# Graph attention and gated experts on one core: next chunk's weights made between the sums, and gathers tied to expert slots

## The edit

Two parts. The weights of chunk c + 1 are made in pieces during chunk c: seven pieces on TensorE, six on VectorE and five on ScalarE, each put behind a fixed step of the chunk; only chunk 0 makes its weights ahead. The points at which VectorE takes a unit of the second graph's sort move with them. In the expert stage a gather of the second graph is issued only once TensorE has reached that gather's slot, with the 66 gathers of a chunk laid evenly over the 9.5 slots that end about 9.5 slots before their use.

```diff
-SORT_AT = (3, 8, 13, 18, 23)
+SORT_AT = (1, 7, 11, 16, 26)
 POINTS = len(SORT_AT)
+PE_WEIGHTS_AT = (2, 8, 13, 17, 19, 23, 25)
+DVE_WEIGHTS_AT = (5, 9, 14, 18, 20, 24)
+ACT_WEIGHTS_AT = (3, 14, 21, 23, 26)
...
+def gather_slot(c, j):
+
+    needed = (FIRST_AT + 1 + c * ITEMS) // 2
+    return max(0, needed - ITEMS + j * ITEMS // (2 * GC))
...
                 for j in range(GC):
                     q = c * GC + j
+                    slot = gather_slot(c, j)
+                    if slot and (j == 0 or slot > gather_slot(c, j - 1)):
+                        pool.wait_ge(hid_ready, 4 * slot)
                     pool.indirect_dma_start(GR[:, c % GATE_RING, j, :], None, gate_table,
...
+            def weight_step(c, k):            # ScalarE: five pieces of what stood ahead of a chunk
...
             for c in range(CHUNKS):
                 p = c % 2
-                act.wait_ge(scores_turned, c + 1)
-                act.activation(rings[p][:, :, D], ones_col.broadcast_to([P, C]), ACT.Identity).then_inc(ones_set, 1)
-                act.wait_ge(exp_ready, c + 1)
-                act.activation(EX, VM[:, 0, :], ACT.Exp).then_inc(exp_done, 1)
-                act.wait_ge(weights_turned, c + 1)
...
                     if q + AHEAD < GNN.steps:
                         distance(q + AHEAD)
+                    if j in ACT_WEIGHTS_AT and c < CHUNKS - 1:
+                        weight_step(c + 1, ACT_WEIGHTS_AT.index(j))
...
                         dve.scalar_tensor_tensor(target, target, falls[:, p, j:j + 1], ps[:, at:at + ROW],
                                                  ALU.mult, ALU.add).then_inc(added, 1)
+                        if j in DVE_WEIGHTS_AT and c < CHUNKS - 1:
+                            weight_step(c + 1, DVE_WEIGHTS_AT.index(j))
...
             for c in range(CHUNKS):
-                weights_of(c)
                 add_chunk(c)
-                if c < CHUNKS - 1:
-                    marks(c + 1)
...
+            def weight_step(c, k):            # TensorE: the same seven transposes
+
+                p = c % 2
+                if k == 0:
+                    if c:
+                        pe.wait_ge(falls_kept, c)
+                    pe.transpose(ps_marks, RV[:, c * C:(c + 1) * C], ident_bf[:, :]).then_inc(marks_turned, 1)
...
+                if k == 2:
+                    pe.wait_ge(resets_kept, c + 1)
+                    pe.wait_ge(rows_landed[p], 16 * C * (c // 2 + 1))
+                    pe.transpose(ps_scores, rings[p][:, :, D], ident[:, :]).then_inc(scores_turned, 1)
...
                     pe.matmul(ps[:, at:at + ROW], hot[:, q % HOTS, :], rings[p][:, j, :],
                               start=True, stop=True).then_inc(summed, 1)
-                    if j == 4 and c < CHUNKS - 1:
-                        pe.wait_ge(falls_kept, c + 1)
-                        turn_marks(c + 1)
+                    if j in PE_WEIGHTS_AT and c < CHUNKS - 1:
+                        weight_step(c + 1, PE_WEIGHTS_AT.index(j))
```

More of the change, by code:

```diff
@@ L719, in distance @@
                                bias=neg_rows[:, c % 2, j:j + 1]).then_inc(apart, 1)
+            def weight_step(c, k):
+                p = c % 2
+                if k == 0:
+                    rows_of(c)
+                if k == 1:
+                    act.wait_ge(scores_turned, c + 1)
+                    act.activation(rings[p][:, :, D], ones_col.broadcast_to([P, C]), ACT.Identity).then_inc(ones_set, 1)
+                if k == 2:
+                    act.wait_ge(exp_ready, c + 1)
+                    act.activation(EX, VM[:, 0, :], ACT.Exp).then_inc(exp_done, 1)
+                if k == 3:
+                    act.wait_ge(weights_turned, c + 1)
+                    act.copy(weights[:, p, 0, :], ps_weights[:, 0:C]).then_inc(weights_kept, 1)
+                    act.activation(weights[:, p, 1, :], ps_weights[:, 0:C], ACT.Identity,
+                                   scale=-1.0).then_inc(weights_kept, 1)
+                if k == 4:
+                    act.wait_ge(falls_turned, c + 1)
+                    act.activation(falls[:, p, :], ps_weights[:, C:2 * C], ACT.Identity, bias=1.0).then_inc(falls_kept, 1)
             act.wait_ge(marks_made, 1)
-            rows_of(0)
+            for k in range(len(ACT_WEIGHTS_AT)):
+                weight_step(0, k)
             for q in range(AHEAD):
@@ L726, in _ @@
                 p = c % 2
-                act.wait_ge(scores_turned, c + 1)
-                act.activation(rings[p][:, :, D], ones_col.broadcast_to([P, C]), ACT.Identity).then_inc(ones_set, 1)
-                act.wait_ge(exp_ready, c + 1)
-                act.activation(EX, VM[:, 0, :], ACT.Exp).then_inc(exp_done, 1)
-                act.wait_ge(weights_turned, c + 1)
-                act.copy(weights[:, p, 0, :], ps_weights[:, 0:C]).then_inc(weights_kept, 1)
-                act.activation(weights[:, p, 1, :], ps_weights[:, 0:C], ACT.Identity,
-                               scale=-1.0).then_inc(weights_kept, 1)
                 act.wait_ge(weights_kept, 2 * c + 2)
@@ L1194, in weights_of @@
                 v2, mm = VM[:, 0, :], VM[:, 1, :]
[L1195 to L1221, removed]
@@ L1222, in weights_of @@
-                dve.tensor_scalar(MF[:, edges], iota_row[0:C, :], brought[:, 2:3], fall, ALU.is_equal,
-                                  ALU.mult).then_inc(falls_ready, 1)
+                if k == 0:
+                    dve.wait_ge(marks_turned, c + 1)
+                    done.add(dve.tensor_scalar(brought[:, 2:3], ps_marks[:, 0:1], -1.0, None, ALU.add))
+                    link(dve.tensor_scalar(EB[:, 1:P + 1], ps_marks, 0.5, BIG, ALU.subtract, ALU.mult), taken)
+                    dve.tensor_tensor_scan(FSB[:, 1:P + 1], EB[:, 1:P + 1], EB[:, 1:P + 1], BIG, ALU.min,
+                                           ALU.min).then_inc(firsts_ready, 1)
@@ new lines, in weight_step @@
+                if k == 1:
+                    dve.wait_ge(resets_turned, c + 1)
+                    dve.tensor_copy(resets[:, :], ps_resets).then_inc(resets_kept, 1)
+                if k == 2:
+                    dve.wait_ge(scores_turned, c + 1)
+                    dve.wait_ge(firsts_ready, c + 1)
+                    done.add(dve.scalar_tensor_tensor(T1[:, edges], EB[:, edges], -1.0, ps_scores, ALU.mult, ALU.min))
+                    link(dve.tensor_tensor(v2[:, edges], ps_scores, EB[:, edges], ALU.min))
+                    done.add(dve.tensor_tensor_scan(AD[:, edges], EB[:, edges], T1[:, edges], -BIG, ALU.min, ALU.max))
+                    link(dve.tensor_tensor_scan(MF[:, edges], EB[:, edges], v2[:, edges], -BIG, ALU.min, ALU.max), lasts)
+                    done.add(dve.tensor_copy(chain[:, p, 0:1], chain[:, 1 - p, C:C + 1]))
+                    done.add(dve.memset(AD[:, 0:1], -BIG))
+                    done.add(dve.tensor_tensor_scan(mm[:, ::-1], EB[:, 1:P + 2][:, ::-1], MF[:, 0:P + 1][:, ::-1], -BIG,
+                                                    ALU.min, ALU.max))
@@ new lines, in weight_step @@
+                if k == 3:
+                    dve.wait_ge(resets_kept, c + 1)
+                    dve.wait_ge(dve_done, done.n)
+                    dve.wait_ge(lasts_turned, c + 1)
+                    dve.tensor_tensor_scan(chain[:, p, 1:C + 1], resets[:, :], ps_lasts, chain[:, p, 0:1],
+                                           ALU.min, ALU.max).then_inc(chain_ready, 1)
+                if k == 4:
+                    dve.wait_ge(chain_turned, c + 1)
+                    done.add(dve.tensor_copy(v2[:, 0:1], ps_chain[:, 1:2]))
+                    link(dve.tensor_copy(brought[:, 0:2], ps_chain))
+                    done.add(dve.scalar_tensor_tensor(AD[:, 0:P + 1], FSB[:, 0:P + 1], ca, AD[:, 0:P + 1], ALU.min, ALU.max))
+                    link(dve.scalar_tensor_tensor(mm, FSB[:, 0:P + 1], cm, mm, ALU.min, ALU.max))
+                    link(dve.tensor_tensor(VM, VM, AD[:, 0:P + 1].rearrange("p (o n) -> p o n", o=1).broadcast_to([C, 2, P + 1]), ALU.add))
+                    link(dve.scalar_tensor_tensor(VM, VM, 0.01, VM, ALU.mult, ALU.max))
+                    dve.tensor_tensor(v2, v2, mm, ALU.subtract).then_inc(exp_ready, 1)
@@ L1225, in add_chunk @@
+                if k == 5:
+                    dve.wait_ge(exp_done, c + 1)
+                    link(dve.tensor_scalar(fall, EX[:, 0:1], 1.0, None, ALU.subtract))
+                    dve.tensor_scalar(MF[:, edges], iota_row[0:C, :], brought[:, 2:3], fall, ALU.is_equal,
+                                      ALU.mult).then_inc(falls_ready, 1)
             def add_chunk(c):
@@ L1245, in add_chunk @@
                                                  ALU.mult, ALU.add).then_inc(added, 1)
+                        if j in DVE_WEIGHTS_AT and c < CHUNKS - 1:
+                            weight_step(c + 1, DVE_WEIGHTS_AT.index(j))
             taken, lasts = Tally(marks_taken), Tally(lasts_ready)
-            marks(0)
+            for k in range(len(DVE_WEIGHTS_AT)):
+                weight_step(0, k)
```

(33 more changed lines are left out.)

## What the kernel has to compute

```python
def gnn(features, indices, W_layer, b_layer, w_a1, b_a1, w_a2, b_a2):
    h = features @ W_layer.T + b_layer
    a1 = (h @ w_a1.T + b_a1)[:, 0]
    a2 = (h @ w_a2.T + b_a2)[:, 0]
    row, col = indices
    v = leaky_relu(a1[row] + a2[col], negative_slope=0.01)
    m = segment_max(v, row, num_segments=n)
    ev = exp(v - m[row])
    att = ev / segment_sum(ev, row, num_segments=n)[row]
    return segment_sum(att[:, None] * h[col], row, num_segments=n)

def ffn(x, W_gat, att_src, att_dst, ..., edge_index):
    h = (x_flat @ W_gat).reshape(M, HEADS, NUM_EXPERTS)
    e = leaky_relu(a_src[src] + a_dst[dst], negative_slope=0.2)
    ...                              # the same softmax and sum by dst, for 4 heads
    scores = layernorm(agg, ln_gamma, ln_beta).reshape(M, HEADS, NUM_EXPERTS).mean(1)
    topk_s, topk_i = top_k(scores, 2)
    w = softmax(topk_s, axis=-1)
    for ei in range(4):
        g = where(topk_i == ei, w, 0.0).sum(-1)
        out = out + g[..., None] * (gelu(x @ W1[ei] + b1[ei]) @ W2[ei] + b2[ei])

x = x + gnn(layernorm(x), edge_index, ...)
x = x + ffn(layernorm(x), ...)
```

## Where the time went without the edit

| | before |
|---|---|
| time, median of 3 runs | 5060.92 us (5057.89 to 5061.3) |
| span of the profiled execution (no separate time of its own is kept) | 6911.7 us |
| TensorE busy, share of the span | 3753.1 us, 54% |
| VectorE busy | 3168.5 us, 46% |
| ScalarE busy | 2519.0 us, 36% |
| GpSimd busy | 2930.0 us, 42% |
| mean granted TensorE clock | 0.727 |

### One profiled run, no edit

How to read it: one execution, slowest core, us unless ns; L and a number is a source line. 1 busy time by engine, 2 the same in 40 slices (tenths; PEclk the granted TensorE clock), 3 DMA queues, 4 the chain that set the end, 5 groups by cost and what they waited for, 6 DMA issues and landing times.

```text
span 6911.7 us, 57628 instructions
## 1 busy us (share of the span) xinstructions
PE 3753.1 (54%) x13909; PEld 2554.0 (37%) x13909; DVE 3168.5 (46%) x7238; ACT 2519.0 (36%) x6769; POOL 2930.0 (42%) x3037
## 2 busy tenths in 40 slices
PE   1433555555555555555557225555555545548987
PEld 1222222233323233223236114344444434436765
DVE  8887455555555555444446001223333222224557
ACT  1211444444444455444454002233233322224521
POOL 0002656566556576656531763333333444440001
PEclk9766677767666677666675557777777777778988
DMA  3113333333333333333336111111111111111138
GB/s 110 57 37 76 83 81 84 81 83 83 80 81 83 81 89 89 87 80 87 84 84 230 13 13 29 24 27 27 27 39 29 24 24 26 23 24 35 39 117 304
DMA packets 270277, 478.83 MB, mean 69 GB/s; under 512 B 78347, under 2 KB 174038, under 8 KB 264332
## 3 DMA queue, kind: packets, MB, share of 16 engines
q0 software_dynamic: 128928, 271.00, 16.5%
q1 hardware_dynamic: 141036, 204.30, 8.7%
HBM read 363.43 MB, written 111.63 MB: 69 GB/s over the span
## 4 chain that ended last, share of the span: by engine, by line
PE 37%; DVE 22%; issue 16%; another core or an unknown queue 15%; ACT 5%; DVEq 4%; POOL 0%; DMA 0%; SPq 0%; ACTq 0%; POOLq 0%
PE ps L1663 14%; PE ps L1717 8%; PE ps L1730 8%; DVE MEM L1244 4%; DVEq L1231 3%; ACT hot L739 2%; DVE MEM L908 2%; DVE MEM L910 2%; ACT hot L718 2%; DVE MEM L1421 2%; PE ps L1693 1%; DVE MEM L921 1%; DVE MEM L922 1%; PE ps L1781 1%
## 5 line engine op out<-in xcount | busy, mean ns | idle before, releaser
L627 POOL DMA_INDIRECT MEM<-h_table,MEM x1856 | 1805.7, 973 | 1733.9 <-DVE MEM L1024 605.5
L1663 PE MATMUL ps<-MEM,hot 128*128 128x257 f32 x3712 | 1497.0, 528 | 732.6 <-ACT hot L739 380.4
L640 POOL DMA_INDIRECT MEM<-gate_table,FI x1122 | 1083.1, 965 | 1589.8 <-DVE MEM L1403 1037.8
L1244 DVE SCALAR_TENSOR_TENSOR MEM<-MEM,FI,ps 128x257 f32 x1856 | 895.3, 482 | 1312.6 <-PE ps L1663 583.5
L1663 PEld LDWEIGHTS ps<-MEM,hot 128*128 128x128 f32 x3712 | 799.8, 248 | 1368.5 <-ACT hot L739 748.1
L718 ACT ACTIVATE hot<-iota_row,FI 128x128 f32<-128x128 f32 x1856 | 735.1, 396 | 887.6 <-PE ps L1663 422.3
L1730 PE MATMUL ps<-MEM 128*128 128x256 f32 x3136 | 811.8, 409 | 216.1 <-issue 199.1
L1717 PE MATMUL ps<-MEM 128*128 128x256 f32 x3136 | 810.8, 410 | 212.3 <-issue 189.8
L739 ACT ACTIVATE hot<-hot,FI 128x128 f32<-128x128 f32 x1856 | 889.0, 479 | 2.2
L1421 DVE TENSOR_TENSOR MEM<-MEM,ps 60x128 f32 x1122 | 314.2, 280 | 1064.8 <-remote 535.6
L1717 PEld LDWEIGHTS ps<-MEM 128*128 128x128 f32 x3136 | 631.0, 205 | 335.4 <-issue 219.8
(11 more groups left out here) (288 smaller groups left out, 3260.9 us busy)
## 6 DMA issues: line engine op xcount, KB each, us to landing
y_rows<-MEM SPq DMA_DIRECT2D x176, 256.0 KB
MEM<-y_rows SPq DMA_DIRECT2D x44, 1024.0 KB, 6.0
MEM<-h_table,MEM POOLq DMA_INDIRECT x1856
h_table<-MEM SPq DMA_DIRECT2D x196, 128.5 KB, 2.7
MEM<-gate_table,FI POOLq DMA_INDIRECT x1122
x_rows<-MEM SPq DMA_DIRECT2D x14, 896.0 KB, 6.7
xT_tiles<-MEM SPq DMA_DIRECT2D x14, 896.0 KB, 4.3
MEM<-xT_tiles SPq DMA_DIRECT2D x98, 128.0 KB
```

Of the source, the lines that this page charges most:

```text
L627: pool.indirect_dma_start(rings[c % 2][:, j, :], None, h_table, bass.IndirectOffsetOnAxis(ap=GI.bitcast(I32)[:, q:q + 1], axis=0)).then_in ...
L640: pool.indirect_dma_start(GR[:, c % GATE_RING, j, :], None, gate_table, bass.IndirectOffsetOnAxis(ap=FI.bitcast(I32)[:, q:q + 1], axis=0)) ...
L1244: dve.scalar_tensor_tensor(target, target, falls[:, p, j:j + 1], ps[:, at:at + ROW], ALU.mult, ALU.add).then_inc(added, 1)
L1663: pe.matmul(ps[:, at:at + ROW], hot[:, q % HOTS, :], rings[p][:, j, :], start=True, stop=True).then_inc(summed, 1)
```

## Measured

Run time went up by 0.68%.

The changed kernel takes 5093.76 us (median, 5092.88 to 5094.58) against 5059.41 us for the kernel before: ratio 1.0068, 95% interval 1.0056 to 1.008. It is slower by 34 us, and the time lies above the predicted range.

What follows compares the result with a forecast made beforehand. The prediction took the three-engine chain between chunks of the sums as the limit, with a gather floor of 2,320 us close behind and possibly binding. Its sum was 5061 - 128, about 4935 us, range 4740 to 5080.

Steps and rivals of the forecast that it cites:

- What goes is VectorE's wait for other engines: Between chunks of the first graph's sums: of a 9.63 us gap, 2 us per chunk go, some 128 us over 64 chunks.
- The floor: First graph's gathers: one every 1.25 us, 36 us per 29, 2,320 us for 1,856; whether it binds already was left open.
- The way to the other side: Sums and expert stage: mid-chunk pieces stall TensorE and VectorE 1 us per chunk beyond savings, paced gathers late; 5120 us, slower 0.17.
- stalls while gathers run: Expert stage: 9 slots in 200 us during a burst of 66 gathers, against 21 without gathers; counted as nothing.
- spread gathers just keep pace: Expert stage: some 7 gathers per slot need 8.7 us, just under the slot's 9.5 us, so GpSimd keeps up.

## Afterwards

### Why the prediction was wrong

The change makes the kernel 34 us slower. The main cause is the score piece (TensorE's third piece, a transpose of the next chunk's gathered scores, which needs all 29 of its gathers) with the pieces behind it. Moved from ahead of a chunk to the middle of the chunk before, they cost more than they take away, in a stage whose length the gathers set. With the pieces alone, the gathers of the expert stage not tied to slots, the kernel took 5096.7 us (ratio 1.0069); with the score piece and all behind it put back to the end of the chunk it took 5055.09 us (ratio 0.9989).

*"What goes is VectorE's wait for other engines": 2 us per chunk, 128 us in all.* This step failed. The time between the last add of a chunk and the first of the next did fall, from 11.73 to 2.88 us. But the time from first to last add of a chunk grew from 25.48 to 34.78 us, by 9.3 us, where the forecast had left some 7.6 us of VectorE's work and register loads in the chunk. A chunk went from 37.29 to 37.88 us; over 63 chunks that is 37 us. The sum counted the waits between two chunks and set the waits of the pieces at their new places to zero. A piece stands between the sums in its engine's order, so an engine that waits for a piece makes no sums either. The timeline of ScalarE in the changed kernel (start, length, engine, line; in brackets the idle time before and what ended it) shows one such wait:

```profile
1523.29 0.40 ACT L730 ACTIVATE hot<-iota_row,FI 128x128 f32<-128x128 f32 x1 [1.62 <-PE ps L1697]
1527.53 0.31 ACT L743 ACTIVATE FI<-FI 29x129 f32<-29x129 f32 x1 [3.84 <-DVE FI L1243]
1527.75 0.48 ACT L764 ACTIVATE hot<-hot,FI 128x128 f32<-128x128 f32 x1
```

and VectorE meanwhile:

```profile
1525.03 0.48 DVE L1269 SCALAR_TENSOR_TENSOR MEM<-MEM,FI,ps 128x257 f32 x1 [1.04 <-PE ps L1697]
...
1527.21 0.28 DVE L1243 TENSOR_TENSOR FI<-FI 29x129 f32<-29x129 f32 x1
1527.42 0.47 DVE L1269 SCALAR_TENSOR_TENSOR MEM<-MEM,FI,ps 128x257 f32 x1
1529.65 0.48 DVE L1269 SCALAR_TENSOR_TENSOR MEM<-MEM,FI,ps 128x257 f32 x1 [1.75 <-PE ps L1697]
```

ScalarE runs ahead of VectorE. It comes to the exponential of the next chunk (line 743) early, stands 3.84 us until VectorE has finished its piece, and makes no one-hot matrix in that time; TensorE runs dry, and VectorE then waits 1.75 us for a sum. From 700 to 2950 us ScalarE waited 229 us in 60 such places. It had waited 261 us in 61 places for the same piece before, between two chunks. So this wait did not go: it moved with its piece to where sums are made. Before (us in total, times, longest us):

```profile
ACT FI L730 <- DVE FI L1219: 261.1, 61, 4.4
```

and in the changed kernel:

```profile
ACT FI L743 <- DVE FI L1243: 229.3, 60, 4.4
```

The steps behind the pieces show it: with the weights ahead, step 20 to 21 took 0.76 us and 21 to 22 took 0.72 us, in pieces 2.40 and 2.21 us.

*The floor: gathers 1.25 us apart, 36 us per chunk; "if it does [bind], the first half of the change gives nothing".* Right, and it should have carried the forecast. In a trace of the kernel before that is as long as its time, the gathers stand 1.284 us apart without a break, 37.2 us for 29, in a chunk of 37.29 us. The prediction left this open since the first trace was stretched, and still booked the 128 us. But the floor is not all. With half the gathers left out the kernel before fell only to 5004.26 us, and the pieces with half the gathers took 5048.18 us. While VectorE also sorts, in the first 45 chunks, the chain and the sums were as slow as 37.8 us without half the gathers too, and in pieces they were slower, not faster: 38.1 us against 37.8 even without the first of these chunks. So no gain was hidden behind the gathers.

*The way to the other side: pieces that wait for scores and rows in mid-chunk stall the engines by 1 us per chunk more than they save, 5120 us.* This was the mechanism, with 0.59 us per chunk on average instead of 1, and unevenly: 17.3 us in the first chunk and 0.32 us in each of the 62 behind it. Its second half, late gathers in the expert stage, did not come: with the pacing alone the kernel took 5058.11 us (ratio 0.9993, 0.9984 to 1.0003).

*Where the 34 us show in the trace.* The score piece stands at step 13 and needs all 29 gathers of the next chunk. In the first chunk GpSimd is not that far yet, and the sums stop (TensorE, start, length, idle time before and what ended it):

```profile
707.64 0.40 PE L1669 MATMUL ps<-ident,MEM 128*29 128x128 f32 x1 [18.14 <-DMA MEM<-h_table,MEM]
```

The first chunk takes 57.29 us instead of 40.01. By the 38th chunk the sums are 26 us later than in the kernel before, and GpSimd pays for it. Its gathers may run two chunks, 58 places of the rings, ahead of the sums, and before the change it already used them up: the closest gather started 0.52 us after the sum that freed its place had ended. In the changed kernel it waits 31 times beyond the usual 0.30 us, 21 us in all, all in the gathers of the 9th to 39th chunk and 26 of these at steps 20 to 26; before, none of its pauses was longer than 0.31 us. The last gather starts at 3034.8 us against 3011.6 us. Behind it 15 more sums are to be made than before: the last add starts 51.2 us later, against 37.6 us. Together 23.2 + 13.6 = 37 us; the spans differ by 38 us, and from the first gather of the expert stage to the end both kernels take the same (5092.4 - 3236.2 = 1856.2 us and 5054.0 - 3197.4 = 1856.6 us). With only the last chunk's score piece put back, the kernel took 5081.93 us, 15 us less than with the pieces alone, 9 of them behind the last gather by the trace. No run changed the first chunk alone, so that most of GpSimd's 21 us come from there (17 of the 26 us) is read from the trace and not shown.

*The expert stage: stalls while gathers run, spread gathers just keep pace.* The stalls were counted as nothing, rightly: 9 slots in 200 us in the stretched trace were 22 in one of true length. But "keeps pace" missed that there was nothing to pace: 1,122 gathers need 1475 us back to back, and no early start was ever to be had.

Not settled: how much of a later chunk's growth is the waits in order and how much the lower clock. Over 2250 us of the sums (busy time of each engine, then the granted clock, the DMA share and GB/s) the changed kernel has a clock of 0.71,

```profile
700.00:2950.00 2250.00, 1530.09 (x4033) 880.79 (x4034) 1363.72 (x3477) 1321.18 (x3815) 1701.37 (x1736) 0.71 0.39 102
```

and the kernel before, in the trace of its true length, 0.79:

```profile
700.00:2950.00 2250.00, 1414.71 (x4086) 760.25 (x4085) 1421.00 (x3522) 1338.11 (x3862) 1716.32 (x1754) 0.79 0.39 103
```

A matmul of the sums took 549 ns instead of 485. No run held the clock or the waits fixed.

### What to carry to other kernels

Ahead of a change to a stage, look for the engine that never waits in it; here GpSimd's gathers, whose start-to-start spacing times their number was the stage's length. Reordering the other engines cannot make that shorter, but through a full ring it can make it longer. A piece moved between other work on engines that run in order keeps its wait: put it where its input is long ready even for the engine that runs furthest ahead, or count the wait again at the new place. And a piece that needs a whole buffer, moved to an earlier place, waits for the buffer's first filling, and at the end leaves more work behind the last transfer: look at the first and the last round of a loop apart from its mean.

Compare the span of a profile with the measured time before reading lengths of stages from it.

### What the runs showed of the hardware

A profiled execution can be stretched unevenly: the same kernel spanned 6912 us in one profile and 5054 us in another, beside times of 5060 and 5056 us. In the stretched one slots went at 9 instead of 22 per 200 us while GpSimd gathered, yet the median spacing of gathers was the same 1.25 us in both.

A gather of 128 rows shows 0.95 us of busy time but comes every 1.25 us, 1.284 us on average in the sums and 1475.2/1121 = 1.316 us in the expert stage. The Trainium skill (Perfetto Trace Analysis, GPSIMD Engine Instruction) says to time GpSimd's instructions by their start-to-start spacing and not by the reported duration; the trace agrees: 29 x 0.98 us of mean busy time would be 28 us, and a chunk took 37.

TensorE's granted clock, as a mean over its two levels of 1.2 and 2.4 GHz, was 0.71 over the sums in pieces against 0.79 with the weights ahead, with the work unchanged. The sums' matmuls had 640 us of idle time before them in pieces and 373 us with the weights ahead.
